# Two graph-attention layers on one core: small vectors loaded as rows, the first step among the preparation, quarter landing places, and roots by group

## What was changed

The vectors w_att, a, and b_fc are loaded as five rows and turned into columns by one TensorE transpose; b_att is loaded to one partition and added by a product with ones. Six warm-up products go instead of twelve. The conversions and transposes of the first step move one preparation group forward, its mask is stored and its first quarter widened during the preparation, and second_weights and the products that take_weights reads move behind it into steps 1 to 3. In step 1 the second half of the next step's pieces is transposed between the products. In the last two groups pieces may also land in a quarter of the group's own four mask rows. The roots and shifts of the second layer norm are made by group on GpSimd, and the normalizing follows each group.

```diff
--- before.py
+++ after.py
@@ -51,26 +51,46 @@
 PLAIN = 5
-WARM = 12
-SLOTS = 12
+WARM = 6
+SLOTS = 20
+def slot_units(s):
+    if s < 4:
+        return {(s, c) for c in range(QUARTERS)}
+    if s < 12:
+        return {(TILES + s - 4, c) for c in range(QUARTERS)}
+    g, c = divmod(s - 12, QUARTERS)
+    return {(TILES + GROUP * g + t, c) for t in range(GROUP)}
+def slot_open(s, k):
+    if s < 4:
+        return True
+    if s < 12:
+        return k // QUARTERS < GROUPS - 2 + (s - 4) // GROUP
+    g, c = divmod(s - 12, QUARTERS)
+    first = QUARTERS * (GROUPS - 2 + g)
+    return first <= k <= first + c and k < STEPS - 1
 def pieces():
-    out, at = [], [-1] * SLOTS
+    out, last = [], {}
     for k in range(STEPS):
-        g = k // QUARTERS
         for t in range(GROUP):
-            s = min((s for s in range(SLOTS) if s < 4 or GROUPS - 2 + (s - 4) // GROUP > g),
-                    key=lambda s: (at[s], s))
-            out.append((k, t, s, at[s] + 1))
-            at[s] = len(out) - 1
+            held = {s: max(last.get(u, -1) for u in slot_units(s)) for s in range(SLOTS) if slot_open(s, k)}
+            s = min(held, key=lambda s: (held[s], s))
+            for u in slot_units(s):
+                last[u] = len(out)
+            out.append((k, t, s, held[s] + 1))
     return out
@@ -115,8 +135,9 @@
         minus1, one = sb("minus1", [P, 1], F32), sb("one", [P, 1], F32)
-        b_col, row_mean, b_att_sb = (sb(n, [P, 1], F32) for n in ("b_col", "row_mean", "b_att_sb"))
-        a_cols = sb("a_cols", [P, 4], F32)
+        row_mean, b_att_sb = sb("row_mean", [P, 1], F32), sb("b_att_sb", [P, 1], F32)
+        a_cols = sb("a_cols", [P, 5], F32)
+        b_col = a_cols[:, 4:5]
         dconst, w1sd, a_sum = sb("dconst", [P, 4], F32), sb("w1sd", [P, 4], F32), sb("a_sum", [P, 2], F32)
@@ -156,7 +177,8 @@
         wT = prep(23, 0, [2 * D])
-        w_ps, wa_ps = banks[:, 0, 0:2 * D], banks[:, 1, 0:6]
+        a_rows = prep(19, 0, [D])[0:5, :]
+        w_ps, a_ps, wa_ps = banks[:, 0, 0:2 * D], banks[:, 1, 0:5], banks[:, 0, 2 * D:2 * D + 6]
         plan = pieces()
@@ -164,7 +186,17 @@
             s = plan[i][2]
-            return adj_sb[:, s, :] if s < 4 else store[:, TILES - 8 + s - 4, :].bitcast(I32)
+            if s < 4:
+                return adj_sb[:, s, :]
+            if s < 12:
+                return store[:, TILES - 8 + s - 4, :].bitcast(I32)
+            g, c = divmod(s - 12, QUARTERS)
+            first = TILES - 8 + GROUP * g
+            return store[:, first:first + GROUP, c * QW:(c + 1) * QW].bitcast(I32)
+        def shaped(i, ap):
+            return ap if plan[i][2] < 12 else ap.rearrange("p (a j) -> p a j", a=GROUP)
         turned = banks[:, 0:4, :].rearrange("p b c -> p (b c)").bitcast(BF16).rearrange(
@@ -185,6 +217,7 @@
             "prep_step", "w0_ready", "w1sd_ready", "w_made", "back_ready", "dconst_ready", "w_turned", "wT_ready", "wa_done"))
+        a_turned, a_ready = sem("a_turned"), sem("a_ready")
         x_turned, xT_ready, h_ready, e_ready, e_held, g_ready, hi_ready, feat_ready = (sem(n) for n in (
@@ -278,17 +311,15 @@
             sp.dma_start(w0, w_fc).then_inc(w_landed, 16)
+            sp.dma_start(w1[:, 0:D], w_gat).then_inc(w_landed, 16)
             for g in range(4):
...
                              x_rows[:, 4 * g:4 * g + 4, :]).then_inc(x_landed[g], 16)
-                if g < 2:
-                    sp.dma_start(a_cols[:, g:g + 1], w_att.rearrange("(s d o) -> s d o", s=2, o=1)[g]
-                                 ).then_inc(a_landed, 16)
             for i, (k, t, s, freed) in enumerate(plan):
...
                 g, c = k // QUARTERS, k % QUARTERS
-                sp.dma_start(landing(i), adj_rows[2 * g + t // 2, t % 2, :, c * QW:(c + 1) * QW]
+                sp.dma_start(landing(i), shaped(i, adj_rows[2 * g + t // 2, t % 2, :, c * QW:(c + 1) * QW])
                              ).then_inc(adj_landed[s], 16)
@@ -350,14 +381,18 @@
                                         ALU.mult).then_inc(dots_out, 1)
-            def roots():
-                first = slice(0, GROUP * NB)
-                pool.wait_ge(var_ready, NB)
-                nc.gpsimd.tensor_tensor(var[:, first], mv[:, first, 1], eps[:, 0:1].to_broadcast([P, GROUP * NB]), ALU.add
-                                        ).then_inc(var_step, 1)
-                pool.wait_ge(var_step, 1)
-                nc.gpsimd.tensor_tensor(rstd[:, first], var[:, first], minus_half[:, 0:1].to_broadcast([P, GROUP * NB]),
-                                        ALU.pow).then_inc(rstd_ready, 1)
+            def root(g):
+                pool.wait_ge(var_ready, g + 1)
+                nc.gpsimd.tensor_tensor(var[:, rows(g)], mv[:, rows(g), 1], eps[:, :], ALU.add).then_inc(var_step, 1)
+                nc.gpsimd.tensor_tensor(shift[:, rows(g)], mv[:, rows(g), 0], minus1[:, :].to_broadcast([P, GROUP]),
+                                        ALU.mult).then_inc(var_step, 1)
+                pool.wait_ge(var_step, 2 * g + 2)
+                nc.gpsimd.tensor_tensor(rstd[:, rows(g)], var[:, rows(g)], minus_half[:, :], ALU.pow
+                                        ).then_inc(rstd_ready, 1)
+                pool.wait_ge(rstd_ready, g + 1)
+                nc.gpsimd.tensor_tensor(shift[:, rows(g)], shift[:, rows(g)], rstd[:, rows(g)], ALU.mult
+                                        ).then_inc(shift_ready, 1)
             def late_roots(g, h):
@@ -374,7 +409,8 @@
                 finish_dots(g)
-            roots()
+            for g in range(NB):
+                root(g)
             for g in range(NB, GROUPS):
@@ -386,11 +422,10 @@
         def _(act):
-            act.dma_start(w1[:, 0:D], w_gat).then_inc(w_landed, 16)
-            for s in range(2):
-                act.dma_start(a_cols[:, 2 + s:3 + s], a_gat.rearrange("(s d) o -> s d o", s=2)[s]).then_inc(a_landed, 16)
-            act.dma_start(b_col[:, :], b_fc.rearrange("(d o) -> d o", o=1)).then_inc(a_landed, 16)
-            act.dma_start(b_att_sb[:, :], b_att.to_broadcast([P, 1])).then_inc(a_landed, 16)
+            act.dma_start(a_rows[0:2, :], w_att.rearrange("(s d) -> s d", s=2)).then_inc(a_landed, 16)
+            act.dma_start(a_rows[2:4, :], a_gat.rearrange("(s d) o -> s (d o)", s=2)).then_inc(a_landed, 16)
+            act.dma_start(a_rows[4:5, :], b_fc.rearrange("(o d) -> o d", o=1)).then_inc(a_landed, 16)
+            act.dma_start(b_att_sb[0:1, :], b_att).then_inc(a_landed, 16)
             act.wait_ge(consts_ready, 6)
@@ -489,7 +524,7 @@
             def norm(g):
-                act.wait_ge(shift_ready, 1)
+                act.wait_ge(shift_ready, g + 1)
                 for t in range(GROUP * g, GROUP * g + GROUP):
@@ -532,14 +567,17 @@
                 first_part(p)
+                if p == PREPS - 3:
+                    store_masks(0)
                 if p == PREPS - 2:
-                    store_masks(0)
+                    widen(0, 0)
             for k in range(1, STEPS + 1):
                 g, s = (k - 1) // QUARTERS, (k - 1) % QUARTERS
-                if s == 0 and g >= 1:
-                    take_sums(g - 1)
                 for n in by_act(k - 1):
-                    widen(k - 1, n)
+                    if k > 1 or n > 0:
+                        widen(k - 1, n)
+                    if n == 0 and s == 0 and g >= 1:
+                        take_sums(g - 1)
                 if k == STEPS - 3:
@@ -594,8 +632,8 @@
                     elu_parts(j // 4 - 1)
-                if j >= TILES - NB:
-                    norm(j - TILES + NB)
+                if j % 4 == 2 and 2 <= j // 4 <= NB + 1:
+                    norm(j // 4 - 2)
             sums_off(NB)
@@ -631,7 +669,7 @@
                     dve.wait_ge(mask_turned, i - 5)
-                nc.vector.tensor_scalar(mask8[:, i % 6, :], landing(i), 0.0, float(MASK_BYTE), ALU.is_gt, ALU.mult
+                nc.vector.tensor_scalar(shaped(i, mask8[:, i % 6, :]), landing(i), 0.0, float(MASK_BYTE), ALU.is_gt, ALU.mult
                                         ).then_inc(converted, 1)
@@ -639,21 +677,22 @@
                 nc.vector.tensor_copy(wT, w_ps).then_inc(wT_ready, 1)
+                dve.wait_ge(a_turned, 1)
+                nc.vector.tensor_copy(a_cols[:, :], a_ps).then_inc(a_ready, 1)
                 link(nc.vector.tensor_scalar(row_mean[:, :], row_mean[:, :], 1.0 / D, None, ALU.mult))
...
                 nc.vector.memset(dconst[:, 2:4], 0.0)
-                dve.wait_ge(a_landed, 16 * 6)
                 dve.wait_ge(wa_done, 1)
...
                 nc.vector.tensor_copy(w1sd[:, 0:2], wa_ps[:, 2:4])
-                nc.vector.tensor_copy(dconst[:, 1:2], wa_ps[:, 5:6])
-                nc.vector.tensor_tensor(dconst[:, 0:1], wa_ps[:, 4:5], b_att_sb[:, :], ALU.add).then_inc(dconst_ready, 1)
+                nc.vector.tensor_copy(dconst[:, 0:2], wa_ps[:, 4:6]).then_inc(dconst_ready, 1)
             def second_weights():
...
                 dve.wait_ge(dconst_ready, 1)
```

(45 more changed lines are left out.)

## The computation

```python
def _L0_gnn_ref(X, A, W_fc, b_fc, w_att, b_att):
    H = X @ W_fc + b_fc
    s_src, s_dst = H @ w_att[:d], H @ w_att[d:]
    scores = s_src[:, None] + s_dst[None, :] + b_att
    scores = jnp.where(A > 0, scores, jnp.float32(NEG_INF))
    return jax.nn.softmax(scores, axis=1) @ H
def _L1_gnn_ref(x, adj, W, a):
    h = x @ W
    e = (h @ a[:D, 0])[:, None] + (h @ a[D:, 0])[None, :]
    e = jnp.where(e > 0, e, NEG_SLOPE * e)
    att_logits = jnp.where(adj > 0, e, MASK_VAL)
    return jax.nn.elu(jax.nn.softmax(att_logits, axis=1) @ h)
x = _layernorm(x + _L0_gnn_ref(x, adj, ...), axis=-1)
x = _layernorm(x + _L1_gnn_ref(x, adj, ...), axis=-1)
```

## Baseline

| | before |
|---|---|
| median of 3 runs, us | 452.68 (451.41 to 452.87) |
| the profiled execution's own time, us | 453.23 |
| its span, us | 451.5 |
| TensorE (PE) busy, us | 415.9 (92%) |
| VectorE (DVE) busy, us | 340.9 (76%) |
| ScalarE (ACT) busy, us | 342.0 (76%) |
| GpSimd (POOL) busy, us | 55.0 (12%) |
| granted TensorE clock, mean | 0.974 |
| first layer's last products end, us | 204.0 |

### One profiled run, no edit

One profiled execution on the slowest core, in us unless ns is written; L12 is line 12 of the kernel. 1 busy time (PEld: TensorE's weight loads), 2 busy tenths in 40 slices (PEclk: granted clock), 3 DMA queues, 4 the chain that ended last, 5 costly groups with the idle time before them and its releaser, 6 DMA issues.

```text
span 451.5 us, 5511 instructions
## 1 busy us (share of the span) xinstructions
PE 415.9 (92%) x1818; PEld 256.4 (57%) x1818; DVE 340.9 (76%) x611; ACT 342.0 (76%) x428; POOL 55.0 (12%) x75
## 2 busy tenths in 40 slices
PE   5869999999999998989989999999999999997991
PEld 3757787878787876865434444444444444442350
DVE  1798878979798987867966676676767777786856
ACT  1566788887888888679698778778787777768954
POOL 1360002112020202022200000000000000005013
PEclk9887999999999999899999999999999999999996
DMA  6999999999997997800000000000000000000211
GB/s 218 410 358 316 397 409 409 407 409 406 407 405 306 349 395 261 301 2 0 0 0 1 1 0 0 0 0 1 0 0 1 0 1 1 1 0 23 70 36 62
DMA packets 23952, 71.82 MB, mean 159 GB/s; under 512 B 3185, under 2 KB 7538, under 8 KB 23922
## 3 DMA queue, kind: packets, MB, share of 16 engines
q1 hardware_dynamic: 23200, 71.38, 41.2%
q10 hardware_dynamic: 722, 0.07, 0.1%
HBM read 69.34 MB, written 2.10 MB: 158 GB/s over the span
## 4 chain that ended last, share of the span: by engine, by line
PE 62%; DVE 19%; ACT 9%; issue 3%; DMA 3%; POOL 2%; ACTq 0%; POOLq 0%; DVEq 0%
PE banks L1029 26%; PE banks L987 24%; DVE deep_ring L772 6%; PE banks L974 5%; PE banks L1042 3%; DVE mask L634 2%; ACT ring L430 2%; ACT deep_ring L468 2%; DVE ring L772 2%; DMA b_att_sb<-in_L_gnn_b_att 2%; PE banks L961 1%; DMA adj_sb<-in_adj 1%; ACT y L519 1%; PE banks L1002 1%; ACT ring L522 1%
## 5 line engine op out<-in xcount | busy, mean ns | idle before, releaser
L987 PE MATMUL banks<-ring,feat 128*128 128x512 f32 x512 | 128.3, 403 | 6.2 <-ACT ring L430 6.2
L1029 PE MATMUL banks<-ring,feats_all 128*128 128x512 f32 x300 | 129.3, 592 | 1.2 <-DVE ring L772 1.2
L772 DVE SCALAR_TENSOR_TENSOR ring<-ring,store 128x1536 f32<-128x1536 f32 x65 | 94.2, 1491 | 39.3 <-ACT ring L468 39.2
L987 PEld LDWEIGHTS banks<-ring,feat 128*128 128x128 f32 x512 | 95.7, 192 | 26.8 <-issue 4.7
L468 ACT ACTIVATE ring<-grow_a,minus,fac 128x1536 f32<-128x1536 f32 x64 | 92.8, 1454 | 23.7 <-PE banks L1029 22.2
L1029 PEld LDWEIGHTS banks<-ring,feats_all 128*128 128x128 f32 x300 | 56.8, 190 | 72.8 <-issue 64.8
L1042 PE MATMUL banks<-deep_ring,feats_all 128*128 128x512 f32 x180 | 80.2, 597 | 4.5 <-DVE deep_ring L772 4.5
L421 ACT COPY store<-banks 128x2048 uint16<-128x2048 uint16 x31 | 57.8, 1865 | 20.0 <-PE banks L974 20.0
L430 ACT CAST ring<-store 128x1024 fp32r<-128x1024 uint8 x62 | 62.7, 1049 | 4.8 <-PE banks L987 2.6
L772 DVE SCALAR_TENSOR_TENSOR deep_ring<-deep_ring,store 128x1536 f32<-128x1536 f32 x30 | 51.3, 1744 | 13.1 <-ACT deep_ring L468 13.1
L697 DVE CAST ring<-store 128x1024 fp32r<-128x1024 uint8 x66 | 45.2, 689 | 19.0 <-ACT store L421 11.5
(11 more groups left out here) (141 smaller groups left out, 297.8 us busy)
## 6 DMA issues: line engine op xcount, KB each, us to landing
store<-in_adj SPq DMA_DIRECT2D x72, 512.0 KB, 7.3
adj_sb<-in_adj SPq DMA_DIRECT2D x56, 512.0 KB, 7.0
x_sb<-in_x SPq DMA_DIRECT2D x4, 512.0 KB, 7.6
out_x<-y SPq DMA_DIRECT2D x5, 256.0 KB, 2.1
out_x<-y SPq DMA_DIRECT2D x6, 128.0 KB, 1.7
store<-in_L_gnn_W ACTq DMA_DIRECT2D x1, 64.0 KB, 2.0
store<-in_L_gnn_W_fc SPq DMA_DIRECT2D x1, 64.0 KB, 2.3
a_cols<-in_L_gnn_a ACTq DMA_DIRECT2D x2, 0.5 KB, 4.7
```

The source lines that it names most:

```text
L772: nc.vector.scalar_tensor_tensor(out=r, in0=r, scalar=1.0, in1=m, op0=ALU.add, op1=ALU.mult).then_inc(weights_ready, 1)
L987: last = nc.tensor.matmul(acc[:, g % 2, :], feat[:, 2 * q + b, part, :], ring1[:, n, b * GROUP * P:(b + 1) * GROUP * P], start=(q == 0 and ...
L1029: ins = nc.tensor.matmul(acc_of(g), feats(j), ring[u][c][:, at_:at_ + BANK], start=j == 0, stop=last)
```

## Measured

The edit saved 0.98% of the run time.

The changed kernel takes 447.61 us (median of 6 runs, 446.23 to 448.40) against 452.05 us of the kernel before in the same comparison. The ratio is 0.9902 with a 95% interval of 0.9879 to 0.9926: faster by 1.0%, 4.4 us, where 12 us were forecast. The profiled execution took 448.4 us with a span of 446.5 us, TensorE busy 416.6 us of it.

What follows compares the result with a forecast made beforehand. TensorE was taken to bound most of the span, with adjacency loading almost level in the first layer; 6.5 us at the start, 3.0 late and 2.5 in the tail made 12 us, giving 441.0 us, between 436.5 and 447.0.

Steps and rivals of the forecast that it cites:

- the start of the first layer: First layer's start: column loads, second_weights and earlier first aggregation, less 1 us for colliding conversions, were to save 6.5 us.
- the first aggregation waits for two converted pieces instead of four: First layer's first aggregation, at 35.94 us: fewer pieces to wait for and its mask already widened, about 2.5 us saved.
- The rows for a and b: Kernel start: TensorE's 2.64 us wait for column loads goes, as rows of 512 bytes land well before x; 2.6 us saved.
- the slower case: Whole kernel: waits in every group, slower quarter landings and a low TensorE clock in preparation give 454.5 us; chance 0.05.
- second_weights out of the preparation and the first step brought forward: First layer's preparation and first aggregation: 2.5 us from VectorE's chain and about 2.5 us from the earlier aggregation.
- give-back: First layer's start: later conversions that collide with GpSimd were to cost about 1 us of the saving.
- Quarters of the group's own mask rows as landing places: Late first layer: landing places run out after 174.09 us; quarters should return most of 3.6 us, say 3.0.
- The roots by group: Tail: VectorE's 3.43 us wait for twenty tiles' reciprocal roots shrinks with group-by-group roots and spread normalizing, about 2.5 us saved.
- The room left by the loads: First layer: 67.1 MB at 409 GB/s take 164 us, so the last piece lands near 175 us and loads allow the gain.

## Looking back

### Why the prediction was wrong

The direction was right. The size was wrong: 12 us were forecast, 441.0 us in all, and 4.4 us came. What the change won is known part by part: the later copy of the sums 3.5 us, the places for late pieces in the group's own mask rows 2.8 us (each taken out alone), and the tail 1.75 us by the profiles. What kept the gain small is the start of the first layer, which was forecast to win 6.5 us (its terms add up to 6.6) and had lost 3.4 us by its third step.

**The main cause: the transposes of two mask pieces placed between and behind the first step's products.** The prediction counted about 2.5 us because the first aggregation waits for two converted pieces instead of four. It took the start of that aggregation as what counts ("whatever starts the aggregation earlier counts in full only as long as the loads keep ahead"), looked for a limit only in the loads, and gave the moved transposes no cost. That step failed. The first products did come 3.85 us earlier, but the change also transposes the third piece of the next step after half of the products and the fourth after all of them. The next mask is stored only when all four are transposed, so ScalarE's store started at 39.06 us, after a wait of 8.57 us. VectorE waited 4.77 us for it with its next widening and, in its own order, did not convert the pieces behind. TensorE then stood 2.84 us for those conversions, and the next step's products took 5.50 us instead of 3.9, at a granted clock of 0.69 in that stretch. With the four transposes put ahead of the products again, and nothing else, the second step came at 40.51 us instead of 43.57 and the kernel took 443.24 us, 0.85% of the time before (3.8 us) less than the changed kernel. No waits for the loads took its place.

On the granted clock, the Trainium skill ("TensorE: Matmul & The Clock Gate", "What's actually happening") says that the array runs at 1.2 GHz by default and at 2.4 GHz after sustained work. The trace agrees: 0.50, the lower level, in the first aggregation, behind a preparation in which TensorE often waited, last for 4.32 us at 30.05 us.

**The rows for a and b, forecast at 2.6 us.** The wait for the column loads vanished, but the first products with x came only 1.1 us earlier, at 9.88 us. The term left out the six warm-up products that the same change removes; the prediction had them only as a part of the slower case. In the profiled run of the changed kernel the small products of the weights took 0.57 us. With twelve warm-ups they took 0.36 us, the first products with x started at 8.95 us, 2.0 us earlier than before the change, and took 1.08 us instead of 1.95, and the time fell by 3.3 us, to 444.58 us. So the shorter warm-up is nearly as large a loss as the order of the transposes. No run had both put right.

**second_weights out of the preparation and the first step brought forward, forecast at 4 us after give-back.** As it stood in the change, with its order of transposes, this move cost time: with all of it undone the kernel took 443.52 us, 4.3 us less than the changed kernel by the ratios, though the two intervals meet at their ends. With only the order repaired it was worth 0.1 us at the second step: 40.51 us with it, 40.61 us with all of it undone, and 443.24 against 443.52 us in all. One reason is shown by rows: the first mask's store now runs on ScalarE for 1.87 us ahead of the last group's exponentials, which start at 27.30 us although their products end near 25.7. In a run with that store one group later, the second step came 0.8 us sooner after the third group of products with x; its time, 441.52 us, cannot be told from the 443.24 us without it, as the intervals overlap. The other is the conversions. The two pieces from 28.43 us took 3.24 us, beside GpSimd's work on the features, while two pieces later on take 1.28 us. The forecast allowed 1 us for that. How much of the rest it explains was not measured alone; with the store later, two such pieces also took only 1.71 us, so the two reasons are not separated.

**Quarters of the group's own mask rows as landing places, forecast at 3.0 us.** Right. Without them the late steps were 6.02 and 7.28 us apart instead of 4.72 and 6.00, and the kernel was 2.8 us slower.

**The roots by group, forecast at 2.5 us.** A little too large. From the second layer's first products to the end the changed kernel needs 1.75 us less in the profiles, 245.7 instead of 247.5 us, and each variant run here, all of which keep the roots by group, needs 245.5 to 245.7. The last wait is shorter, 1.88 us for ScalarE instead of 3.43 us for VectorE, not gone. This term was not run alone.

**The copy of the sums behind the first widening, not forecast.** ScalarE now copies a finished group's sums after it has widened the first quarter of the next group. This stood in the same diff and was passed over. With the copy put first again, each group of four steps lasts 20.52 us instead of 20.09 and TensorE waits 0.80 us at its boundary; the kernel took 450.84 us, 3.5 us more. Without this piece the changed kernel would hardly have been faster at all (ratio 0.9980, interval 0.9955 to 1.0005). That the forecast had the right direction is in part owed to it, and so to luck.

**The room left by the loads, whose last piece was forecast near 175 us.** Right in what matters: the changed kernel shows no waits for landings late in the layer. But the last pieces came only between 184 and 188 us, where 289 GB/s still arrived. The loads wait in turn for the places that conversions free (63.2 us in all between 100 and 200 us), and from 160 to 170 us only 288 GB/s arrived instead of the 409 that the forecast took to the end. The best variant run here, with both the transposes and the store put back, took 441.52 us and already waits 2.1 us for landings.

### What to carry to other kernels

An earlier first product is worth nothing by itself: here the first aggregation came 3.85 us earlier and the third step 3.4 us later. Follow the first two or three steps through every engine's order, and ask which event releases the next step's data. A piece of work put between products to let them start sooner also delays whatever waits for the last such piece, and what stands behind that in an engine's program, as VectorE's conversions did here. When a change has several parts, price each line of the diff, the ones that look like tidying too: here a swapped copy was worth as much as the named parts.

### What the runs showed of the hardware that was not expected

With six warm-up products the start differed between profiled executions of kernels whose first instructions are the same: the same small product took 0.56 to 0.57 us in four of them, among them the changed kernel's, and 0.36 us in two others. In kernels that also share the first step the aggregation began at 29.71 us where they took 0.36 us, and at 30.98 and 32.09 us where they took 0.56 and 0.57 us. The granted clock of the profile does not show it: it reads 1.00 from 5.9 to 9.2 us in the changed kernel, with its 0.57 us, and 0.73 in an execution with 0.36 us, so there the durations of equal instructions tell more than that column. The Trainium skill ("TensorE: Matmul & The Clock Gate", "The HAM clock gate (the "warmup" mystery)") says that the number of products before the clock rises varies from run to run. The two durations fit that; no run here counts the products.

VectorE's small operations of second_weights took 1.17 and 1.27 us in the preparation, beside GpSimd, and 0.21 us each when they ran in step 1, with GpSimd idle.
